# A two-pass cross-attention: the second pass written out, nine tiles per row-sum matmul, maxima turned inside it

## The diff under test

The first pass: context chunk 1 is loaded and split earlier, chunk 0's keys are stored within `prepare`, VectorE makes the first pair's differences and sums group by group as the keys of chunk 1 come out, and steps begin after the first of them. Ten more half-products thus fall behind steps (246, where 236 did). The stacked queries are copied in two halves during the pass.

The second pass: all loops are written out; a row-sum matmul follows nine tiles (ten in a group's first run), 28 in all where there were 44. Only group 0's maxima are turned ahead of the pass; each later group's within the group before it, through the bank of the sums, a staging copy and GpSimd, which also multiplies by the reciprocal and adds the bias for groups 0 to 2.

```diff
--- prepare
             sp.dma_start(w_raw["wk"][:, :, :], weights("WkT")).then_inc(wk_in, 16)
+            sp.dma_start(c.raw[1][:, :, :], c.dram["ctx"][1]).then_inc(c.ctx_in[1], 16)
             sp.dma_start(w_raw["wv"][:, :, :], weights("WvT")).then_inc(wv_in, 16)
-            sp.wait_ge(c.s_lo, 1)
-            sp.dma_start(c.raw[1][:, :, :], c.dram["ctx"][1]).then_inc(c.ctx_in[1], 16)
+            for w in range(2):
+                store_keys(sp, c, 0, w, 2 * w + 2)
...
             split_chunk(pool, c, 0)
+            split_chunk(pool, c, 1)
             pool.wait_ge(s_whi, 2)
             pool.tensor_tensor(c.wv_lo[:, :, :], w_raw["wv"][:, :, :], f32(c.wv_hi[:, :, :]), ALU.subtract).then_inc(s_const, 1)
-            split_chunk(pool, c, 1)
--- project_context
-    FIRST = 2 * KT
+    FIRST = KT + 1
+    LAST = 2 * (len(ITEMS) * KT - FIRST)
...
-            for p in range(AHEAD):
-                project(FIRST + p // 2, p % 2)
-            pe.wait_ge(s_pair, 2)
+            pe.wait_ge(s_pair0, 2)
             scores(0, dif, k_dif, s_dif)
...
-                p = part_at(i)
-                if p is not None:
-                    project(FIRST + p // 2, p % 2)
+                if i < LAST:
+                    project(FIRST + i // 2, i % 2)
...
+                    if n == 1:
+                        even, odd = f32(k_hi[0][:, at, :]), f32(k_hi[1][:, at, :])
+                        dve.tensor_tensor(k_dif[0][:, at, :], even, odd, ALU.subtract).then_inc(s_pair0, 1)
+                        dve.tensor_tensor(k_sum[0][:, at, :], even, odd, ALU.add).then_inc(s_pair0, 1)
...
-            sp.wait_ge(s_out, 4 * len(ITEMS))
-            for place_, part in ((0, f32(c.q_hi[:, :, :])), (1, f32(c.q_hi[:, :, :])), (2, c.q_lo)):
-                stack_copies(sp, c.stacks, part, place_, s_stack)
+                if at == 3 and o // 4 >= len(ITEMS) - RING and o // 4 < len(ITEMS) - 1:
+                    sp.wait_ge(s_out, o + 1)
+                    queries(o // 4 - (len(ITEMS) - RING))
--- attend_context
+    RUNS = (10, 9, 9, 9, 9, 9, 9)
+    TURN = 6
...
+            for g in range(G - 1):
+                if g:
+                    pool.wait_ge(s_out, g)
+                pool.wait_ge(s_stage, g + 1)
+                for h in range(HG * (g + 1), HG * (g + 2)):
+                    take_row(pool, h, stage, s_row[0])
+                    pool.wait_ge(s_row[0], HG // 2 + h - HG + 1)
+                pool.wait_ge(s_rs, g + 1)
+                pool.wait_ge(s_whole, g + 1)
+                weigh(pool, g)
...
+            for T in range(TILES):
+                for pair in (2 * T + PAIRS, 2 * T + PAIRS + 1):
+                    if pair < 2 * TILES:
+                        scores(pair)
+                weighted(T)
+                if T - 1 in starts[1:]:
+                    sums(run_of(T) - 1)
+                g, u = divmod(T, PER_G)
+                if u == TURN and g + 1 < G:
+                    if g:
+                        pe.wait_ge(s_rs, g)
+                    pe.wait_ge(s_shift, 4 + 2 * (g + 1))
+                    turn(pe, den)
...
+            for T in range(TILES):
+                g, u = divmod(T, PER_G)
+                add(T)
+                if g + 1 < G:
+                    if u == 1:
+                        shifts(g + 1)
+                    if u == TURN + 1:
+                        dve.wait_ge(s_turned, g + 2)
+                        if g:
+                            dve.wait_ge(s_row[0], HG // 2 + HG * g)
+                        dve.tensor_copy(stage, den[:, :]).then_inc(s_stage, 1)
+                if u == 3 and g:
+                    invert(g - 1)
+                if u == PER_G - 1:
+                    dve.wait_ge(s_pv, T + 1)
+                    if g:
+                        dve.wait_ge(s_norm, g)
+                    dve.tensor_copy(whole[:, :], o[:, :]).then_inc(s_whole, 1)
```

More of the change, by code:

```diff
@@ L101, in split_chunk, with store_keys @@
     pool.tensor_tensor(c.lo[b], raw[:, :, :], f32(c.hi[b]), ALU.subtract).then_inc(c.s_lo, 1)
+def store_keys(sp, c, n, w, done):
+    two = slice(2 * w, 2 * w + 2)
+    sp.wait_ge(c.k_hi_done, done)
+    sp.dma_start(c.k_dram[n, two, 0].rearrange("g p k -> p g k"),
+                 f32(c.k_hi[n % 2][:, two, :])).then_inc(c.k_hi_out[n % 2][w], 16)
+    sp.wait_ge(c.k_lo_done, done)
+    sp.dma_start(c.k_dram[n, two, 1].rearrange("g p k -> p g k"), f32(c.k_lo[:, two, :])).then_inc(c.k_lo_out[w], 16)
 def prepare(nc, c):
@@ L257, in project_context @@
     STEPS = BLOCKS * PER_BLOCK
-    AHEAD = 4
-    FIRST = 2 * KT
-    BUSY = 2 * (len(ITEMS) - 2 - 2) * KT
+    FIRST = KT + 1
+    LAST = 2 * (len(ITEMS) * KT - FIRST)
     ABS = 3
@@ L266, in count @@
         return kinds[:o].count(kind)
[L268 to L274, removed]
     def finished(i):
-        parts = range(AHEAD) if i == 0 else [part_at(i - 1)]
-        return [FIRST + p // 2 for p in parts if p is not None and p % 2]
+        return [FIRST + (i - 1) // 2] if i % 2 == 0 and 0 < i <= LAST else []
     with ExitStack() as stack:
@@ L299, in project_context @@
             sem(n) for n in ("v_done", "pair", "dif", "size", "tot", "max", "best", "stack"))
-        k_hi_out = [[sem(f"k_hi_out{b}{w}") for w in range(2)] for b in range(2)]
-        k_lo_out = [sem(f"k_lo_out{w}") for w in range(2)]
+        k_hi_out, k_lo_out, s_pair0 = c.k_hi_out, c.k_lo_out, sem("pair0")
         v_out = [sem(f"v_out{w}") for w in range(2)]
@@ L317, in load, with queries @@
                 sp.dma_start(c.raw[i % 2][:, :, :], c.dram["ctx"][ITEMS[i][1]]).then_inc(c.ctx_in[i % 2], 16)
+            def queries(half):
+                for place_, part in ((0, f32(c.q_hi[:, :, :])), (1, f32(c.q_hi[:, :, :])), (2, c.q_lo)):
+                    for j in range(HG):
+                        heads = slice(H // 2 * half + j, H // 2 * half + H // 2, HG)
+                        sp.dma_start(f32(c.stacks[HD * place_:HD * place_ + HD, heads, :]),
+                                     part[HD * j:HD * j + HD, 2 * half:2 * half + 2, :]).then_inc(s_stack, 16)
             load(2)
@@ L324, in _ @@
                     load(o // 4 + 3)
-                if at % 2 == 0:
+                if at % 2 == 0 or n == 0 and kind == "k":
                     continue
@@ L328, in _ @@
                 if kind == "k":
[L329 to L334, removed]
+                    store_keys(sp, c, n, w, count("k", o + 1))
                 else:
@@ L346, in _ @@
                 sp.wait_ge(v_out[w], 16 * NCH)
-            sp.wait_ge(s_stack, 16 * 3 * HG)
+            sp.wait_ge(s_stack, 16 * 2 * 3 * HG)
         @block.gpsimd
@@ L359, in pairs @@
                 pool.tensor_tensor(k_dif[m % 2][:, :, :], even, odd, ALU.subtract).then_inc(s_pair, 1)
[L361 to L364, removed]
+            for i in range(2, len(ITEMS)):
+                if i % 4 == 2 and i > 2:
                     pairs(i // 4)
@@ L410, in _ @@
                 if i + 1 < STEPS:
-                    if (i + 1) % PER_BLOCK == 0:
-                        pe.wait_ge(s_pair, 2 * ((i + 1) // PER_BLOCK + 1))
+                    m, g, t, half = place(i + 1)
+                    if t == half == 0:
+                        if m == 0:
+                            pe.wait_ge(s_pair0, 2 * g + 2)
+                        elif g == 0:
+                            pe.wait_ge(s_pair, 2 * m)
                     pe.wait_ge(s_size, i + 1)
@@ L432, in evacuate @@
                         act.wait_ge(k_hi_out[n % 2][at // 2], 16 * (n // 2))
-                        act.wait_ge(s_pair, 2 * (n // 2))
+                        if n < 4:
+                            act.wait_ge(s_pair0, 2 * at + 2)
+                        else:
+                            act.wait_ge(s_pair, 2 * (n // 2 - 1))
                     act.activation(k_hi[n % 2][:, at, :], bank, ACT.Identity, bias=c.bk[:, at:at + 1]).then_inc(k_hi_done, 1)
@@ L492, in stack_copies @@
             engine.tensor_copy(dst, src).then_inc(s_copy, 1)
[L495 to L532, removed]
@@ L536, in attend_context @@
 def attend_context(nc, c):
     CHUNKS = 3
[L545 to L549, removed]
-    PAIRS = 3
[L551 to L557, removed]
+    PER_G = NCH * KT
+    TILES = G * PER_G
+    SLOTS = 6
+    PAIRS = 3
+    RUNS = (10, 9, 9, 9, 9, 9, 9)
+    TURN = 6
+    starts = [g * PER_G + sum(RUNS[:b]) for g in range(G) for b in range(len(RUNS))]
@@ L558, in attend_context, with run_of, adds @@
+    def run_of(T):
+        return max(b for b, s in enumerate(starts) if s <= T)
+    def adds(T):
+        b = run_of(T)
+        return starts[b] - b + max(T - starts[b], 1)
     with ExitStack() as stack:
@@ L561, in attend_context @@
         val = [sb(f"val{b}", [P, KT, P]) for b in range(CHUNKS)]
-        pr = sb("pr", [P, RING, HG, N])
+        pr = sb("pr", [P, SLOTS, HG, N])
         tot = [sb(f"tot{b}", [P, HG, N]) for b in range(2)]
@@ L573, in attend_context, with turn, take_row, weigh @@
         s_row = [sem(f"row{half}") for half in range(2)]
```

(218 more changed lines are left out.)

## What the kernel has to compute

```python
x = x + xattn(layernorm(x), ctx)     # 512 queries, 8192 context rows, 512 wide, 16 heads of 32
x = x + sparse_self_attention(layernorm(x))
x = x + mixture_of_experts(layernorm(x))

def xattn(q_in, kv_in):              # the part that the change touches
    q, k, v = heads(q_in @ Wq.T + bq), heads(kv_in @ Wk.T + bk), heads(kv_in @ Wv.T + bv)
    attn = softmax(q @ k.T / sqrt(32))
    return join(attn @ v) @ Wo.T + bo
```

## Where the time went without the edit

| what | value |
|---|---|
| time, median of three runs (lowest to highest) | 1787.1 us (1786.76 to 1789.56) |
| the profiled execution: time, span | 1786.59 us, 1784.9 us |
| busy over the span: PE, DVE, ACT, POOL | 1585.6, 1146.3, 988.5, 317.7 us |
| 100 to 300 us (first pass): PE, DVE, ACT busy | 200.00, 146.14, 128.15 us |
| starts of three absolute values near the first pass's end | 546.95, 548.55, 550.59 us |
| last reduction of the maxima (DVE L478) | starts 591.78 us, takes 0.69 us |
| 660 to 1180 us (second pass): PE, DVE, ACT busy | 518.34, 447.84, 442.05 us |
| granted TensorE clock, 40 to 60, 600 to 620, 660 to 1180 us | 0.85, 0.74, 1.00 |

### Profiler output for the unedited kernel

The page is one execution under the profiler, slowest core; times in us unless marked ns, Lnnn a source line. Parts: engine busy times, 40 slices in busy tenths (PEclk is TensorE's granted clock), DMA queues, the critical chain, the costliest instruction groups (busy, mean ns, idle before and its releaser), DMA issues. The chain is left out here.

```text
span 1784.9 us, 22660 instructions
## 1 busy us (share of the span) xinstructions
PE 1585.6 (89%) x7576; PEld 785.8 (44%) x7576; DVE 1146.3 (64%) x1815; ACT 988.5 (55%) x1201; POOL 317.7 (18%) x122
## 2 busy tenths in 40 slices
PE   6799999999996499999999999997877607699999
PEld 4566666666653333333333333333343205344444
DVE  5277777767767488898888888883965393120002
ACT  2266666666666488888888888870444401122221
POOL 4664555565440100000000000001000000100001
PEclk9899999999999799999999999998968857699999
DMA  3544444344431864444444444414100270268883
GB/s 141 212 161 170 163 156 176 143 166 177 156 116 36 221 168 118 118 115 116 117 108 116 112 118 118 118 47 71 28 20 1 97 285 2 112 249 314 315 314 104
DMA packets 116980, 249.67 MB, mean 140 GB/s; under 512 B 9497, under 2 KB 25881, under 8 KB 112418
## 3 DMA queue, kind: packets, MB, share of 16 engines
q1 hardware_dynamic: 115184, 244.42, 43.4%
q0 software_dynamic: 1280, 4.20, 0.7%
q10 hardware_dynamic: 434, 0.01, 0.0%
HBM read 182.00 MB, written 61.34 MB: 136 GB/s over the span
## 5 line engine op out<-in xcount | busy, mean ns | idle before, releaser
L699 ACT ACTIVATE att_pr<-att_sc 128x1024 f32<-128x1024 f32 x512 | 496.4, 1022 | 86.1 <-PE att_sc L631 86.0
L471 DVE CUSTOM_DVE_ANT_0 ctx_size<-ctx_tot,ctx_size 128x512 f32<-128x512 f32 x512 | 333.3, 689 | 153.4 <-PE ctx_tot L398 150.4
L729 DVE TENSOR_TENSOR att_tot<-att_tot,att_pr 128x2048 f32<-128x2048 f32 x168 | 385.1, 2292 | 25.2 <-ACT att_pr L699 18.7
L446 ACT ACTIVATE ctx_size<-ctx_dif 128x1024 f32<-128x1024 f32 x256 | 262.4, 1025 | 131.9 <-PE ctx_dif L398 131.9
L631 PE MATMUL att_sc<-g_stacks,att_kst 98*128 98x512 f32 x1024 | 307.5, 422 | 1.6 <-ACT g_stacks L519 1.1
L631 PEld LDWEIGHTS att_sc<-g_stacks,att_kst 98*128 98x128 f32 x1024 | 172.2, 188 | 238.6 <-ACT att_pr L699 211.8
L642 PE MATMUL att_o<-att_pr,att_val 128*32 128x512 f32 x2048 | 272.7, 605 | 0.1
L398 PE MATMUL ctx_dif<-ctx_k_dif,f_q_hi 32*128 32x512 f32 x512 | 128.9, 500 | 26.0 <-ACT ctx_size L446 21.6
L729 DVE TENSOR_TENSOR att_tot<-att_pr 128x2048 f32<-128x2048 f32 x44 | 100.8, 2292 | 59.7 <-ACT att_pr L699 59.7
L398 PE MATMUL ctx_tot<-ctx_k_sum,f_q_hi 32*128 32x512 f32 x512 | 128.2, 499 | 0.0
L1049 POOL MEMSET o_mix_bv<- 128x64 f32 x1 | 0.2, 157 | 629.7 <-POOLq L762 629.7
(11 more groups left out here) (268 smaller groups left out, 2135.0 us busy)
## 6 DMA issues: line engine op xcount, KB each, us to landing
m_w<-in_W SPq DMA_DIRECT2D x30, 2048.0 KB, 12.7
att_kst<-keys_scratch SPq DMA_DIRECT2D x192, 256.0 KB, 3.7
f_raw<-in_ctx SPq DMA_DIRECT2D x32, 1024.0 KB, 5.8
keys_scratch<-f_k_hi SPq DMA_DIRECT2D x32, 512.0 KB, 2.8
keys_scratch<-f_k_lo SPq DMA_DIRECT2D x32, 512.0 KB, 3.2
values_scratch<-ctx_v SPq DMA_DIRECT2D x32, 512.0 KB, 3.2
att_val<-values_scratch SPq DMA_DIRECT2D x64, 256.0 KB, 2.6
rows_scratch<-mix_blank SPq DMA_DIRECT2D x1, 3840.0 KB, 26.5
```

The lines of the kernel that those rows point to most:

```text
L446: act.activation(size[:, i % ABS, :], dif[:, :], ACT.Abs).then_inc(s_size, 1)
L471: dve.tensor_tensor_reduce(out=size[:, i % ABS, r * CH:(r + 1) * CH], in0=tot[i % 2][:, r * CH:(r + 1) * CH], in1=size[:, i % ABS, r * CH: ...
L699: act.activation(pr[:, T % RING, 2 * s:2 * s + 2, :], sc[(2 * T + s) % PAIRS][:, :].rearrange("p (j q) -> p j q", j=2), ACT.Exp, scale=SCA ...
L729: dve.tensor_tensor(total[:, :, :], so_far, pr[:, (TILES * g + u) % RING, :, :], ALU.add).then_inc(s_add, 1)
```

## A guess before measuring

Three stretches of one serial program, each ended by another limit (TensorE's work in the second pass), so gains add: -17, -13 and -12 make -42, or 1745 us, 8 times in 10 between 1730 and 1762.

## Measured

Faster: a run takes 1.6% less time than it did.

The changed kernel takes 1758.55 us (median of four runs, 1753.34 to 1762.96) where the kernel before takes 1786.93 beside it: a ratio of 0.9843, with a 95% interval of 0.9815 to 0.9871. The profiled execution took 1758.62 us, its span is 1756.8.

What follows compares the result with a forecast made beforehand.

Steps and rivals of the forecast that it cites:

- 17 us at the first pass: Start of the first pass: steps begin 25 us sooner, prologue gives back about 4, half-products 4; net -17 us.
- 13 between the passes: Between the passes: earlier query copies save about 9 us, turning one group about 6, key loads return 2; net -13.
- 12 in the second: Second pass: sixteen fewer sums save 16.7 us, less three turnings under 2 and first-run stalls; net -12 us.
- The 2 us set against it for key loads: Between the passes: key loads competing with weight loads may give back 2 us.
- The early start: First pass: step 0 starts near 55 us and step 3 near 61 in place of 74.55 and 85.61, worth 25 us.
- The 4 us that a heavier prologue was to give back: Start of the first pass: the heavier prologue loses about 4 us of the 25 us gained.
- one small VectorE difference stands between GpSimd and the steps: Start of the first pass: only this replaces the wait for GpSimd's whole-chunk sums and differences, making steps 25 us sooner.
- the ten more half-products: First pass: ten more ride behind steps, at 2.0 us a step against 1.6, giving 4 us back.
- the sum of sixteen saved matmuls: Second pass: sixteen fewer sum matmuls, at 1.04 us each, save 16.7 us of TensorE's work.
- a short wait: Second pass: with VectorE tighter, the first run of a group should stall TensorE 1 to 2 us.
- The other side of the bet: Second pass: written-out code starves TensorE by 0.2 us per tile, costing 51 us, about 1796 us; chance of slower 0.03.

## Review

### Why the prediction was right in its direction and too high in its gain

1745 us was predicted, between 1730 and 1762, and 1758.55 measured: inside the range, 13.5 us above the forecast. The sum of three gains, 17 us at the first pass, 13 between the passes and 12 in the second, came out as 13, 17 and about nothing. That the first two together gave just the 30 us that were said is luck: one came out smaller and the other larger.

The main cause of the measured gain is waiting ahead of the second pass that went away. With the new first pass alone, and the old second pass behind it, the kernel took 1761.6 us against 1785.3 beside it: 23.7 us of the gain of about 28. The steps of maxima no longer wait for GpSimd's whole-chunk sums and differences (step 3 starts 26.7 us sooner), and the copies of the queries are done when the pass ends (10.7 us of idle time became 0.5).

Between the passes the prediction held: 10.2 us from the copies where 9 was said, 6.9 from turning (transposing) the maxima of four heads in place of sixteen where 6 was said. The 2 us set against it for key loads showed as one wait of 1.2 us.

First pass, 17 us predicted, 12.9 measured. The early start was worth 26.7 us, not 25. The 4 us that a heavier prologue was to give back weren't taken: the first keys of chunk 1 left ScalarE at 47.61 us, 3.5 sooner than before. The step that failed is that one small VectorE difference stands between GpSimd and the steps, taken at no price: two of the four differences met a GpSimd subtraction that was under way and took 4.35 and 4.73 us in place of 0.68, and the lead at step 24 was 9 us smaller. With GpSimd's subtraction held back until the differences were made, all of them took 0.68 us and the pass was 8.5 us shorter from its first step on. The term for the prologue stood in for part of this loss by luck. From step 24 to the last the pass takes 4.8 us longer than before, where 4 was said for the ten more half-products: of the bare steps (those without a half-product), which now all stand at the end, six follow each other at 1.91 us in a stretch with a granted clock of 0.63, where 1.6 was assumed.

Second pass, 12 us predicted, 0.7 measured, and 2.2 lost behind it. The step that failed is the sum of sixteen saved matmuls (the ones that sum a run of tiles) less a short wait. First, a sum sets the exponentials back by 0.86 us (2.99 between tiles in place of 2.13), not by 1.04, its busy time: 13.8 saved, not 16.7. That TensorE was busy 518.34 of 520 us didn't show that its work alone sets the pace.

Second, the wait at the first sum of a group was forecast as 1 to 2 us from VectorE's longer list; the net of 12 left only 2.7 us for all these waits together (16.7 less 2 less 12). In groups 1 and 2 it sets the tiles back by 3.5 us beyond a tile and a sum, in group 3 by 1.7 (0.75 before the change), and each later group's start by another 0.8. What lengthened VectorE's work was GpSimd: with GpSimd's row moves and normalising cut to one column, and VectorE's list unchanged, groups 1 to 3 were 7.3 us shorter and TensorE's wait in group 1 fell from 1.8 to 0.3 us. Of the 7.3, 3.3 go with a lower granted clock behind the wait in groups 1 and 2: with the second pass unchanged and only GpSimd's split in the first pass held back, the wait was the same, the clock didn't fall, and groups 1 and 2 were 1.65 us shorter each.

Third, small terms: each of three turnings 0.4 us, the first group's start 1.3 us later and one wait for keys that sets the tiles back by 1.4. Together these take back nearly all of the 13.8. Behind the pass, the sum of a last run of nine tiles ends later than that of four and makes the next stage wait 2.2 us more; 0.9 of it is that this sum took 1.93 us in place of 1.07, at the lower clock. With runs of six and a last one of four the next stage's start was back at 8.7 us behind the last exponential, as before the change. The turnings, the first group's start and the wait for keys are read from the two traces and weren't tried apart.

The other side of the bet, a written-out pass that starves TensorE of instructions, didn't come: tiles follow each other at 2.13 us in both kernels.

Going back to six tiles per sum cost 9 us, so that part of the change pays as it stands. Part of the 9 us is a collision: with six tiles the first sums of groups 1 and 2 waited 2.5 us each for the staging copy of the next group's maxima, and group 1 grew by 4.7 us. In the last group, which has no such copy, nine tiles saved only 1.2 us where four saved sums of 0.86 are 3.4. The second pass as a whole gained nearly nothing: what it saved in sums went into waits at the group's start.

### What to carry to other kernels

Work moved to an idle engine is free only if it shares nothing with the engine that is relieved: before giving GpSimd an SBUF operation, look at whether VectorE then runs operations of two SBUF tiles. Here the normalising had cost VectorE 0.69 and 0.49 us per group; on GpSimd it made VectorE's four additions beside it take 10.61 us in place of 9.42, which is 1.2 us again. Price a saved instruction by how far it sets back the next ones of the engine that sets the pace, not by its busy time. And look at waits at the seams between stages first: all of the gain came from ahead of the first exponential, and the 582 us from there to the last one, where sixteen sums were saved, gave 0.7.

### What the runs showed of the hardware

A VectorE operation with two SBUF inputs and a GpSimd operation that reads SBUF held each other up. The difference that started 0.78 us after GpSimd's subtraction ended 0.54 us after it (4.35 us, alone 0.68), while operations with one PSUM and one SBUF input kept to 0.75 and 0.69 us beside such subtractions. The Trainium skill says on "SBUF — State Buffer", section "Who interferes with whom", "A DVE instruction with two SBUF inputs contends with a GpSimd instruction that reads SBUF", and that issue order decides which of them blocks. The trace agrees, with 4.35 us against 0.68 for the difference that began second.

In the second pass it is GpSimd that mostly waits: with the widths cut to one column, four casts of 2x1 still took 9.10 us, one per addition of 2.29. With runs of six tiles, where VectorE stood idle for 2.08 us, casts of 2x512 took 0.61 us each; beside the additions of the changed kernel's group 1 they took 2.5 to 2.6.

A wait of TensorE can cost more than its length, and need not. The same wait at the first sum of group 1 (1.75 us in the changed kernel, 1.74 in the same kernel with GpSimd's split in the first pass held back) lay in a stretch of 10 us with a mean granted clock of 0.83 in the former, so partly at the lower of its two levels (1.2 and 2.4 GHz), and of 1.00 in the latter; the group took 146.80 and 145.15 us, with additions of the same lengths. Why the clock fell in one execution and not in the other stays open.
